# Inverting 64x64 unit triangles of a gated delta rule from 32x32 diagonal blocks on four partition quarters, and a later memset on GpSimd

## The edit

The levels 1 to 4 work on the two 32x32 diagonal blocks of each chunk, so on four quarters of 32 partitions, each with 32x32 weights and 16 columns; only level 5 joins the two blocks of a chunk, with 32x32 weights and 32 columns. Level 5 copies quarters instead of using a mask. Uw, its memset and the copies into it are gone: the two last products are done chunk by chunk from U, the second into two banks. GpSimd calls `clear_output` after the ternary pieces and the low weights instead of before them.

```diff
@@ delta_rule: helpers @@
+        BL = CK // 2
+        QUARTERS = range(P // BL)
         def side(tile, l, bit):
             return tile[:, :, :].rearrange("p t (b s n) -> p t b s n", s=2, n=1 << l)[:, :, :, bit, :]
-        def chunk_side(tile, t, c, l, bit):
-            return tile[c * CK:(c + 1) * CK, t, :].rearrange("p (b s n) -> p b s n", s=2, n=1 << l)[:, :, bit, :]
+        def inner(g):
+            return slice(g * BL, (g + 1) * BL), slice(g % 2 * BL, (g % 2 + 1) * BL)
+        def diagonal(tile, t, g):
+            part, at = inner(g)
+            return tile[part, t, at]
+        def block_side(tile, t, g, l, bit):
+            part, at = inner(g)
+            return tile[part, t, at].rearrange("p (b s n) -> p b s n", s=2, n=1 << l)[:, :, bit, :]
+        def held_side(tile, t, g, l, bit):
+            return tile[g * BL:(g + 1) * BL, t, :].rearrange("p (b s n) -> p b s n", s=2, n=1 << l)[:, :, bit, :]
         def mask_side(m, l, bit):
             half = m[:, l, :].rearrange("p (b s n) -> p b s n", s=2, n=1 << l)[:, :, bit, :]
         def packed(b_, part, l):
-            return b_[:, part * W // 4:(part + 1) * W // 4].rearrange("p (t b n) -> p t b n", t=TPS, n=1 << l)
-
-        def chunk_packed(b_, part, t, c, l):
-            at = part * W // 4 + t * CK // 2
-            return b_[c * CK:(c + 1) * CK, at:at + CK // 2].rearrange("p (b n) -> p b n", n=1 << l)
+            return b_[:, part * W // 8:(part + 1) * W // 8].rearrange("p (t b n) -> p t b n", t=TPS, n=1 << l)
+        def both(view, l):
+            return view.unsqueeze(2).broadcast_to([P, TPS, 2, BL >> (l + 1), 1 << l])
+        def block_packed(b_, part, t, g, l):
+            at = part * W // 8 + t * BL // 2
+            return b_[g * BL:(g + 1) * BL, at:at + BL // 2].rearrange("p (b n) -> p b n", n=1 << l)
+        def halves(view):
+            return view.rearrange("p t (k b) n -> p t k b n", k=2)
+        def last_packed(b_, g):
+            return b_[g * BL:(g + 1) * BL, 0:TPS * BL].rearrange("p (t n) -> p t n", t=TPS)
...
-        NTb, U, L, ZS = ([sb(f"{n}{e}", [P, TPS, CK]) for e in E2] for n in ("NTb", "U", "L", "ZS"))
-        Uw = [sb(f"Uw{e}", [P, TPS, P]) for e in E2]
+        NTb, U, L = ([sb(f"{n}{e}", [P, TPS, CK]) for e in E2] for n in ("NTb", "U", "L"))
+        ZS = [sb(f"ZS{e}", [P, TPS, BL]) for e in E2]
...
                     if has(q):
                         output_scales(q)
                     if has(f):
-                        clear_output(f)
                         if f in TERN_OVER:
                             for i in range(PIECES):
                                 ternary_over(TERN_OVER.index(f) * PIECES + i)
                             for i in range(WPARTS):
                                 pool.wait_ge(whi_done, WPARTS * f + i + 1)
                                 weights_low(i // 2, i % 2)
+                        clear_output(f)
                         query_scales(f)
...
+                                if l == LEVELS - 1:
+                                    for g in QUARTERS[1::2]:
+                                        last = nc.scalar.copy(ZS[e][g * BL:(g + 1) * BL, :, :], last_packed(B_[e], g))
+                                    last.then_inc(zs_done[e], 1)
+                                else:
+                                    nc.scalar.copy(side(ZS[e], l, 0), packed(B_[e], 0, l)).then_inc(zs_done[e], 1)
...
-                    if has(f):
-                        for e in E2:
-                            act.wait_ge(u_done[e], upper_joined(f, LEVELS - 1))
-                            for c in range(CPT):
-                                last = nc.scalar.copy(Uw[e][rows(c), :, rows(c)], U[e][rows(c), :, :])
-                            last.then_inc(u_done[e], 1)
...
-                            nc.scalar.copy(PQ[e][f % 2][:, :, :, :, :].rearrange("p t c s n -> p t (c s) n")[:, :, 0::CPT + 1, :],
-                                           tiles(A_[e]).rearrange("p t (c n) -> p t c n", c=CPT))
+                            for c, bank_ in enumerate((A_[e], B_[e])):
+                                nc.scalar.copy(PQ[e][f % 2][:, :, c, c, :], chunks(bank_))
...
-                    nc.vector.copy_predicated(side(L[e], 0, 0), mask_side(mL, 0, 0), packed(F1[e], 0, 0)).then_inc(u_done[e], 1)
+                    nc.vector.copy_predicated(halves(side(L[e], 0, 0)), halves(mask_side(mL, 0, 0)), both(packed(F1[e], 0, 0), 0)).then_inc(u_done[e], 1)
 
                 def level(f, e, l):
                     dve.wait_ge(y_mm[e], upper_products(f, l))
-                    nc.vector.copy_predicated(side(U[e], l, 1), mask_side(mU, l, 1), packed(A_[e], 0, l)).then_inc(u_done[e], 1)
+                    if l == LEVELS - 1:
+                        for g in QUARTERS[0::2]:
+                            last = nc.vector.tensor_copy(U[e][g * BL:(g + 1) * BL, :, BL:CK], last_packed(A_[e], g))
+                        last.then_inc(u_done[e], 1)
+                    else:
+                        nc.vector.copy_predicated(halves(side(U[e], l, 1)), halves(mask_side(mU, l, 1)), both(packed(A_[e], 0, l), l)).then_inc(u_done[e], 1)
 
                 def level_across(f, e, l):
                     dve.wait_ge(y_mm[e], lower_products(f, l))
-                    nc.vector.copy_predicated(side(L[e], l, 0), mask_side(mL, l, 0), packed(B_[e], 1, l)).then_inc(u_done[e], 1)
+                    nc.vector.copy_predicated(halves(side(L[e], l, 0)), halves(mask_side(mL, l, 0)), both(packed(B_[e], 1, l), l)).then_inc(u_done[e], 1)
...
                 def lower_across(f, e):
                     pe.wait_ge(nt_done[e], f + 1)
                     for t in range(TPS):
-                        for c in range(CPT):
-                            last = nc.tensor.matmul(F1[e][rows(c), t * CK // 2:(t + 1) * CK // 2], NTb[e][rows(c), t, :], identc[rows(c), 0::2],
-                                                    start=True, stop=True)
+                        for g in QUARTERS:
+                            part, at = inner(g)
+                            last = nc.tensor.matmul(F1[e][part, t * BL // 2:(t + 1) * BL // 2], diagonal(NTb[e], t, g),
+                                                    identc[part, at.start:at.stop:2], start=True, stop=True)
                     last.then_inc(idz_mm[e], 1)
...
-                                    for c in range(CPT):
-                                        last = nc.tensor.matmul(chunk_packed(B_[e], 0, t, c, l), NTb[e][rows(c), t, :], chunk_side(L[e], t, c, l, 0),
-                                                                start=True, stop=True)
+                                    if l == LEVELS - 1:
+                                        for g in QUARTERS[0::2]:
+                                            last = nc.tensor.matmul(B_[e][(g + 1) * BL:(g + 2) * BL, t * BL:(t + 1) * BL], NTb[e][g * BL:(g + 1) * BL, t, BL:CK],
+                                                                    diagonal(L[e], t, g), start=True, stop=True)
+                                    else:
+                                        for g in QUARTERS:
+                                            last = nc.tensor.matmul(block_packed(B_[e], 0, t, g, l), diagonal(NTb[e], t, g), block_side(L[e], t, g, l, 0),
+                                                                    start=True, stop=True)
                                 last.then_inc(z_mm[e], 1)
                         if l == 1 and has(f):
                             queries_in(f, 1, 0)
                                 pe.wait_ge(zs_done[e], f * (LEVELS - 1) + l)
                                 pe.wait_ge(u_done[e], upper_joined(f, l - 1))
                                 for t in range(TPS):
-                                    for c in range(CPT):
-                                        last = nc.tensor.matmul(chunk_packed(B_[e], 1, t, c, l), U[e][rows(c), t, :], chunk_side(ZS[e], t, c, l, 0),
+                                    for g in QUARTERS:
+                                        last = nc.tensor.matmul(block_packed(B_[e], 1, t, g, l), diagonal(U[e], t, g), held_side(ZS[e], t, g, l, 0),
                                                                 start=True, stop=True)
                                 last.then_inc(y_mm[e], 1)
                         for e in E2:
                                     ge(pe, s_done[e], f * UPDATES)
                                     ge(pe, o1_done[e], f * RS)
                                 for t in range(TPS):
-                                    for c in range(CPT):
-                                        last = nc.tensor.matmul(chunk_packed(A_[e], 0, t, c, l), ZS[e][rows(c), t, :], chunk_side(U[e], t, c, l, 1),
-                                                                start=True, stop=True)
+                                    if l == LEVELS - 1:
+                                        for g in QUARTERS[1::2]:
```

(25 more changed lines are left out.)

## What the kernel has to compute

```python
g = jnp.cumsum(g.reshape(b, h, n, chunk), axis=-1)          # chunk = 64
decay = jnp.tril(jnp.exp(jnp.tril(g[..., :, None] - g[..., None, :])))
tri = jnp.tril(jnp.einsum('bhnck,bhndk->bhncd', k_beta, k) * decay, -1)
eye = jnp.eye(chunk, dtype=jnp.float32)
Tm = jsl.solve_triangular(eye + tri, jnp.broadcast_to(eye, tri.shape), lower=True)
v_new = Tm @ v_beta
k_cum = Tm @ (k_beta * jnp.exp(g)[..., None])
...
S, outs = jax.lax.scan(step, S0, (mv(q), mv(k), mv(v_new), mv(k_cum), mv(g), mv(decay)))
```

## Where the time went without the edit

| What | us, or share |
|---|---|
| Time, median of 3 runs (range) | 509.74 (508.21 to 510.29) |
| The profiled execution's own time | 509.68 |
| Its span on the slowest core | 507.9 |
| Busy in the span: TensorE / VectorE / ScalarE / GpSimd | 416.2 / 332.5 / 216.5 / 131.1 |
| The three product groups of the levels (lines 2281, 2252, 2269), busy | 25.0, 24.9, 19.8 |
| 392 to 412 us (levels of the last pair), busy: TensorE / VectorE / ScalarE | 19.58 / 18.92 / 7.45 |
| TensorE, line 2021, waiting for GpSimd's dc_wlo, 2 times | 7.5 |
| 368 to 374 us (after the second of these waits), granted clock | 0.72 |

### Its profile

One profiled execution on the slowest core, in us unless ns is written; L12 is line 12 of the kernel. 1 busy time (PEld: TensorE's weight loads), 2 busy tenths in 40 slices (PEclk: granted clock), 3 DMA queues, 4 the chain that ended last, 5 costly groups with the idle time before them and its releaser, 6 DMA issues. The chain is left out here.

```text
span 507.9 us, 10634 instructions; the slowest of 8 cores (499.6 to 507.9 us)
## 1 busy us (share of the span) xinstructions
PE 416.2 (82%) x4128; PEld 330.7 (65%) x4128; DVE 332.5 (65%) x811; ACT 216.5 (43%) x509; POOL 131.1 (26%) x213
## 2 busy tenths in 40 slices
PE   4689999974998667359999997989798999975890
PEld 1347777753556456247998896869687898852560
DVE  7467787847896448245668973999479974532453
ACT  2444666523332136204276463644644433511341
POOL 4501311331001221541254229240734110101001
PEclk9699999996799768657599997999989999976696
DMA  7700000002400000522000200002000000000001
GB/s 176 180 1 1 2 0 1 2 0 85 93 0 0 0 2 3 139 77 85 3 23 1 83 6 22 2 2 86 3 1 2 3 3 1 2 0 0 0 2 41
DMA packets 18113, 14.38 MB, mean 28 GB/s; under 512 B 10336, under 2 KB 16272, under 8 KB 18064
## 3 DMA queue, kind: packets, MB, share of 16 engines
q1 hardware_dynamic: 18064, 13.71, 10.1%
HBM read 13.17 MB, written 0.54 MB: 27 GB/s over the span
## 5 line engine op out<-in xcount | busy, mean ns | idle before, releaser
L1734 DVE SCALAR_TENSOR_TENSOR gd_YK<-gd_bk,dc_cw,gd_YK 128x511 f32<-128x511 f32 (+2 forms) x48 | 35.1, 740 | 2.0 <-ACT gd_YK L1563 1.2
L2021 PE MATMUL gd_bk<-gd_xhi,dc_whi 128*128 128x512 f32 x40 | 21.1, 527 | 15.9 <-ACT gd_KK L1597 8.4
L329 ACT ACTIVATE at_PT<-at_psT 128x512 f32<-128x512 f32 x40 | 24.0, 599 | 21.5 <-PE at_psT L536 21.0
L451 DVE TENSOR_REDUCE at_nm<-at_psN 128x1 fp32r<-128x512 f32 (+2 forms) x48 | 23.0, 508 | 13.5 <-PE at_psN L520 13.0
L1675 ACT COPY gd_ZS<-gd_bk 128x128 f32<-128x128 f32 x40 | 10.7, 267 | 36.3 <-PE gd_bk L2252 36.3
L2281 PE MATMUL gd_bk<-gd_U,gd_ZS 64*64 64x32 f32 x640 | 25.0, 230 | 1.3 <-issue 1.2
L519 PE MATMUL at_psN<-at_KZ,at_QT 128*128 128x128 f32 (+2 forms) x64 | 22.0, 402 | 4.2 <-DVE at_nm L451 2.5
L1658 ACT COPY gd_O<-gd_bk 64x128 f32<-64x128 f32 x56 | 13.4, 259 | 27.0 <-PE gd_bk L2210 26.9
L2252 PE MATMUL gd_bk<-gd_L,gd_NTb 64*64 64x32 f32 x640 | 24.9, 231 | 0.0
L2252 PEld LDWEIGHTS gd_bk<-gd_L,gd_NTb 64*64 64x64 f32 x640 | 22.9, 148 | 2.0 <-issue 1.8
L2281 PEld LDWEIGHTS gd_bk<-gd_U,gd_ZS 64*64 64x64 f32 x640 | 23.1, 148 | 1.6 <-issue 1.5
(11 more groups left out here) (409 smaller groups left out, 1209.1 us busy)
## 6 DMA issues: line engine op xcount, KB each, us to landing
dc_wh<-in_L_attn_W_qkvz SPq DMA_DIRECT2D x4, 1024.0 KB, 5.5
dc_wout<-in_L_attn_W_out SPq DMA_DIRECT2D x1, 1024.0 KB, 11.5
gd_gb<-gates SPq DMA_DIRECT2D x16, 64.0 KB, 4.4
prep<-in_L_ffn_w_fc SPq DMA_DIRECT2D x1, 1024.0 KB, 9.3
prep<-in_L_ffn_w_proj SPq DMA_DIRECT2D x1, 1024.0 KB, 9.6
prep<-in_L_ffn_w_down SPq DMA_DIRECT2D x1, 704.0 KB, 10.3
prep<-in_L_ffn_w_gate SPq DMA_DIRECT2D x1, 640.0 KB, 8.5
prep<-in_L_ffn_w_up SPq DMA_DIRECT2D x1, 640.0 KB, 9.5
```

The lines of the kernel that those rows point to most:

```text
L329: nc.scalar.activation(PT[s % RPT][:, i, :], psT[n % RT][:, :], ACT.Exp).then_inc(exp_done, 1)
L451: done = nc.vector.tensor_reduce(out[:, k, col:col + 1], ps[:, c:c + (k + 1) * P], AX.X, ALU.max)
L1734: nc.vector.scalar_tensor_tensor(out[:, s:W], bank_[:, 0:W - s], cw[:, j, head(f, e), CONVK - 1 - s:CONVK - s], out[:, s:W], ALU.mult, ALU ...
L2021: ins = nc.tensor.matmul(out[:, :], w[:, k, e, col * DK:(col + 1) * DK], x[:, k, :], start=k == 0 and i == 0, stop=k == DC - 1 and i == le ...
```

## Measured

Run time went up by 4.3%.

The changed kernel takes 531.14 us (median of 10 runs) against 509.61 us for the kernel before, measured beside it (10 runs): a ratio of 1.0426, 95% interval [1.0399, 1.0452], so 4.3% slower. One of the ten executions, 548.27 us, had one die of the chip at a lower granted clock and is left out of the ratio. The profiled execution spans 532.0 us on its slowest core.

What follows compares the result with a forecast made beforehand. The prediction took TensorE as the limit where the change acts, with quarter products about even. From 509.7 us it took 12 for the clearing and 1 for smaller copies, giving 497 us, range 485 to 530.

Steps and rivals of the forecast that it cites:

- Where TensorE stood before: Joins of the last pair of heads: TensorE is the limit, busy 19.58 of 20.00 us, VectorE close behind with 18.92.
- The gap between quarter products: Level products: gap halves with the columns from 30 to 15 ns, so 50 us instead of 54, about even.
- count of added matrix instructions, 1,664: Products of the levels and the first crossing: 1,792 become 3,328 and 128 become 256 matrix instructions.
- The copies that widened U to 128x128: Widening copies: hidden behind the query products, so taking them away gives nearly nothing.
- The 1 us put down for smaller copies: Smaller ScalarE copies: may give 1 or 2 us; 1 us entered in the sum.
- The clearing on GpSimd: Output memset moved last: key projections of two pairs stop waiting, 7.5 us, plus 2.7 and 1.7 us of lowered clock; together 12.
- The other side: Matrix instructions: least gap of 25 to 30 ns costs 30 to 49 us, less 12; about 535 us; chance of slower 0.32.

## Afterwards

### Why the prediction was wrong

**Where TensorE stood before: right.** It was the limit in the levels (19.58 of 20.00 us busy in the last pair's). But a second limit lay right behind it and was not seen: it used up a block of 256 instructions in 4.27 us there, and the fetch of a block takes 3.8 us.

**The gap between quarter products: wrong in size, and it was the wrong quantity.** The prediction let the gap fall from 30 to 15 ns with the halved columns and found 50 us of products against 54, about even. The array did better than that: 63 quarter products start in 0.53 us, 8.4 ns each. (The prediction's count of added matrix instructions, 1,664, left out 128 of the two last products; these took 3.8 us in the last pair instead of 3.7.) The step that failed is that the array's gap was taken for the time of the product. The kernel's levels hold twice the instructions, and TensorE got these in blocks of 16 KB, one in 3.6 to 4.1 us, about 15 ns for each instruction and so 30 ns for a weight load with its matmul. For 847 of each in the levels of a pair that makes 847 x 30 = 25 us, and the three later pairs measured 25.9, 24.1 and 25.0 us, where 16.6, 16.9 and 16.6 us were measured before. The idles of TensorE that the profile puts down to issue, that is, to nothing that another engine or a transfer of data did, rose from 1.9 to 36.2 us.

**The main cause of the outcome** is therefore the supply of instructions to TensorE. With the products on quarters alone, the clearing left in its old place, the kernel took 537.8 us against 509.4 us, 28.4 us more, and 22.6 of these lie in the levels of the three later pairs. The whole changed kernel (531.1 us) with its copies, masks and waits kept but 1,152 matrix instructions taken out took 508.8 us, 22.4 us less, where the array's own time for them is 10 us at the gap of full clock and 16 us at that of the lower one. With 768 useless matrix instructions of the same shape put in, it took 557.5 us, its cores 23 us longer for 6 more blocks, where the array itself needs 6 to 10 us for them; the levels of the three later pairs grew by 5.9 us on average for 1.5 blocks. These last two kernels were run once and twice; the copies and waits are the next limit, as with fewer products TensorE waited 8.8 us for VectorE's copies. The Trainium skill, page "Runtime: NRT & Kernel Launch", section "Instruction fetch mechanics", has the blocks as the traces show them, 16 KiB or 256 instructions streamed by a DMA queue of the sequencer, and calls the cost of crossing a block mostly hidden. It was so in the kernel before (1.9 us) and is not so here, where TensorE uses up a block in some 2 us: the measurement decides.

**The clock.** It is lower too, and the idles seem to be why: the granted clock in the levels of the three later pairs was 1.00 before and averages 0.60 to 0.63 after. In those of pair 2 it was 1.00 from 349 to 354 us and 0.50 from 356 to 372 us, with the first issue idle, of 1.74 us, ending at 354.57 us between them. Inside the levels the round of the fetch is much the same at either level, 3.65 us from 352.06 us and 3.6 to 4.0 us after it. Behind them the clock costs: from the end of the levels of the last pair to the end of the two last products it is 9.1 us at a mean clock of 0.73, where before it was 6.7 us at 1.00, and the transposes at its start last 1.97 us instead of 1.09. What share of the 28 us is the clock's own was not separated.

**The copies that widened U to 128x128: right that they were hidden.** The levels and what follows show no gain from leaving them out. The 1 us put down for smaller copies can't be seen.

**The clearing on GpSimd: right, the term a little too large.** The prediction gave it 12 us, 7.5 of waiting and 4.4 of lowered clock. Moved alone it brought the kernel from 509.4 to 500.6 us, 8.8 us (ratio 0.9841 [0.978, 0.9903]), and the wait for the low weights disappeared. Beside the quarters it was worth 6.7 us (537.8 to 531.1 us).

**The other side.** The prediction's strongest rival was a least gap of 25 to 30 ns for a matrix instruction that does not shrink with its columns, at about 535 us. Its time is near the 531.1 us measured, which lies outside the predicted 485 to 530 us, but its mechanism is not what the runs show, and that the two figures of 30 ns agree is luck: the array's gap shrank to 8.4 ns, and the 30 ns are the mean interval at which a weight load and its matmul arrive. The prediction also said that the trace before could not exclude a floor. That was true of the array, but the trace had a sign of the other limit in it: 33 blocks on the instruction queue, spaced 4.3 us in the levels of the last pair, a stretch in which the change doubles the instructions.

### What to carry to other kernels

Cutting matmuls into smaller tiles that run side by side pays only while instructions still arrive fast enough: count the instructions of a dense stretch, divide by 256, and compare the stretch with that many rounds of the fetch, here 3.8 us each. An "issue" idle of some 2 us in the middle of a group, coming back every 126 or so weight loads and matmuls, is the sign of it. An engine's queue that waits in order for something late (here a memset behind TensorE's transposes) should do the work that others wait for first: that was worth 8.8 us by itself.

### What was not expected of the hardware

- Products on 32x32 tiles in four quarters started 8.4 ns apart at full clock, against 30 ns for 64x64 tiles in two halves. The Trainium skill, page "TensorE: Matmul & The Clock Gate", part "Packing small matmuls — row/col tiling", has tiles of different row groups overlap; this trace agrees.
- Products on 64x64 and 32x32 tiles in turn hardly overlapped: 0.56 us for one of each at a granted clock of 0.50, and 949.8 us for the kernel before with 896 of the small ones mixed in.
- A large transfer of data may hold up the fetch of an instruction block: at a load of 1 MB of weights (DMA share 0.95 from 233.8 to 236.3 us of the changed kernel) TensorE stood still for 5.12 us instead of 2, as the timeline shows:

```profile
238.90 0.77 PE L2299 MATMUL gd_bk<-gd_ZS,gd_U 32*32 32x16 f32 x42 [5.12 <-issue]
```

The idle of 4.65 us in the kernel with half of the products lies at such a load too (DMA share 0.83 from 291 to 293 us). But two other loads of the changed kernel (0.87 from 292 to 295 us, 0.88 from 353 to 356 us) have idles of 1.95 and 1.74 us beside them, no longer than the rest. There the blocks followed each other at their usual distance (3.8 and 3.7 us), while at the long idle of the changed kernel one came 7.1 us after the other. That the load and the long idle are cause and effect is argued from where they lie, not tried.
